# Retention outputs over two PSUM banks, projection blocks over two instead of three

## What was changed

The retention outputs of group k go to RB for even k and to PJ2 for odd k, and each waits for the copy of the group two before it instead of the one before it. The ring of all its users keeps PJ0 and PJ1 from the start; the switch from three to two banks at the start of attention, with its wait, goes away.

```diff
--- before.py
+++ after.py
@@ -346,6 +346,7 @@
         RB = top.enter_context(nc.psum_tensor("RB", [128, 512], F32))
         SP_ = [top.enter_context(nc.psum_tensor(f"S{i}", [128, 512], F32)) for i in range(2)]
         SR = [SP_[0], SP_[1], RB, PJ[2]]
+        RBS = [RB, PJ[2]]
         with ExitStack() as ps1:
             TPB = ps1.enter_context(nc.psum_tensor("TPB", [128, 2048], BF16))
         with ExitStack() as ps2:
@@ -847,9 +848,9 @@
 
         def tensor_program(te):
             n_pj = [0]
-            width = [3]
+            width = [2]
             filled = {}
-            holder = [None, None, None]
+            holder = [None, None]
 
             def bank(signal, reads=1):
 
@@ -925,17 +926,20 @@
                     te.wait_ge(s["sm"], (q * 4 + g + 1) * 2)
                     te.wait_ge(s["qg"], q * 4 + g + 1)
                     te.wait_ge(s["mb"], q * 4 + (2 if g < 2 else 4))
-                    te.wait_ge(s["re"], q * 4 + g)
+                    k = q * 4 + g
+                    if k >= 2:
+                        te.wait_ge(s["re"], k - 1)
+                    out_bank = RBS[k % 2]
                     for c4 in range(4):
                         c = g * 4 + c4
                         o0 = c4 * 128
-                        te.matmul(RB[:, o0:o0 + 128], qb[:, c * 128:(c + 1) * 128], pkvb[:, p * 128:(p + 1) * 128],
+                        te.matmul(out_bank[:, o0:o0 + 128], qb[:, c * 128:(c + 1) * 128], pkvb[:, p * 128:(p + 1) * 128],
                                   start=True, stop=False)
                         if c:
-                            te.matmul(RB[:, o0:o0 + 128], qg[:, c * 128:(c + 1) * 128],
+                            te.matmul(out_bank[:, o0:o0 + 128], qg[:, c * 128:(c + 1) * 128],
                                       Mb[:, (c - 1) * 128:c * 128], start=False, stop=False)
                         for hh in range(2):
-                            mm = te.matmul(RB[:, o0 + hh * 64:o0 + hh * 64 + 64],
+                            mm = te.matmul(out_bank[:, o0 + hh * 64:o0 + hh * 64 + 64],
                                            sd[g % 2][:, hh * 512 + c4 * 128:hh * 512 + (c4 + 1) * 128],
                                            vb[:, c * 128 + hh * 64:c * 128 + hh * 64 + 64], start=False,
                                            stop=(hh == 1))
@@ -1048,8 +1052,6 @@
                     te.wait_ge(s["rec"], 240)
                     te.wait_ge(s["sm"], 128)
                     te.wait_ge(s["re"], 64)
-                    te.wait_ge(s[holder[2][0]], holder[2][1])
-                    width[0] = 2
                 for e in range(66):
                     for f in ((e, e + 1) if e % 2 == 0 and e < 64 else ()):
                         ib, j = f // 16, f % 16
@@ -1575,7 +1576,7 @@
                     if k >= 4:
                         sc.wait_ge(s["rs"], k - 3)
                         sc.wait_ge(s[f"rst{k % 4}"], 16 * (k // 4))
-                    sc.copy(out=rst[k % 4], in_=RB[:, :]).then_inc(s["re"], 1)
+                    sc.copy(out=rst[k % 4], in_=RBS[k % 2][:, :]).then_inc(s["re"], 1)
 
                 yield
                 yield
```

## What the kernel has to compute

```python
# layer 1: retention with 16 heads of 64
qkv = layernorm(x) @ W_qkv                       # 1024 -> 3072
ret = einsum('bhtd,bhsd->bhts', q, k) * decay    # causal, decaying
r = ret @ v + (q @ past_kv) * 1024
x1 = x + group_norm(r)
# layer 2: attention with 8 heads, 5 experts each, gated
logits = layernorm(x1) @ [Ws | Wd]               # gates: top 3 of 5
q, k, v = gated sums over experts of x @ Wq, x @ Wkv   # 1024 -> 2560, 5120
out = softmax(q k^T / 8) v ;  y = x1 + gated sum of out @ Wo
```

## Baseline

| | before |
|---|---|
| time, median of 3 runs | 1747.97 us (1745.04 to 1802.23) |
| profiled execution, its own time | 1746.12 us |
| its span, slowest core | 1744.2 us |
| TensorE busy, share of the span | 1657.2 us, 95% |
| ScalarE busy | 997.2 us, 57% |
| VectorE busy | 1042.9 us, 60% |
| TensorE's waits for RB in the first 150 us | 1.2 us |
| TensorE's waits for a ring bank at L895, 150 to 660 us | 1.0 us (0.5 for kB, 0.5 for qB) |

### Profiler output for the unedited kernel

How to read it: one execution, slowest core, us unless ns; L and a number is a source line. 1 busy time by engine, 2 the same in 40 slices (tenths; PEclk the granted TensorE clock), 3 DMA queues, 4 the chain that set the end, 5 groups by cost and what they waited for, 6 DMA issues and landing times.

```text
span 1744.2 us, 50569 instructions; the slowest of 8 cores (1736.7 to 1744.2 us)
## 1 busy us (share of the span) xinstructions
PE 1657.2 (95%) x17609; PEld 1041.8 (60%) x17789; DVE 1042.9 (60%) x2117; ACT 997.2 (57%) x1819; POOL 916.1 (53%) x1164
## 2 busy tenths in 40 slices
PE   4999999998899999999999999999999999999988
PEld 3656656575666666665666666566556565556554
DVE  7565655677875444455555535556675666663567
ACT  4554545666630077767766655655655555666674
POOL 2133125767746777777777645544544444443332
PEclk9999999999999999999999999999999999999999
DMA  9799976999962355546645223222224323320636
GB/s 234 134 164 182 170 120 132 196 206 218 192 110 46 59 114 113 123 116 119 115 85 112 56 35 59 41 42 40 45 46 109 55 48 77 66 64 26 197 109 226
DMA packets 268281, 191.84 MB, mean 110 GB/s; under 512 B 201730, under 2 KB 242820, under 8 KB 268036
## 3 DMA queue, kind: packets, MB, share of 16 engines
q1 hardware_dynamic: 228132, 143.63, 36.3%
q0 software_dynamic: 39904, 44.96, 18.5%
HBM read 152.24 MB, written 41.94 MB: 111 GB/s over the span
## 4 chain that ended last, share of the span: by engine, by line
PE 76%; DVE 8%; issue 5%; ACT 5%; SPq 2%; POOL 2%; DMA 1%; DVEq 0%; ACTq 0%; POOLq 0%
PE PJ L1017 43%; PE PJ L895 8%; PE U L1075 6%; PE PJ L904 5%; PE S L1062 4%; ACT P L1705 3%; PE RB L1062 3%; PE PJ L1085 2%; DVE Mf L1213 2%; DVE prod L1364 1%; SPq L417 1%; PE PJ L1113 1%; DMA gnbB<-gnb 1%; DVE zs L1462 1%; PE S L920 1%
## 5 line engine op out<-in xcount | busy, mean ns | idle before, releaser
L1017 PE MATMUL PJ<-wF,xn 128*128 128x512 bf16 (+3 forms) x6043 | 887.6, 298 | 22.1 <-DVE prod L1364 8.6
L1017 PEld LDWEIGHTS PJ<-wF,xn 128*128 128x128 bf16 x6144 | 513.1, 98 | 342.6 <-issue 95.8
L1364 DVE TENSOR_TENSOR prod<-PJ,gatesf 128x512 bf16<-128x512 f32 (+3 forms) x768 | 348.9, 486 | 491.0 <-PE PJ L1017 488.0
L1705 ACT ACTIVATE P<-S,bias 128x512 bf16<-128x512 f32 x512 | 323.4, 683 | 404.8 <-PE S L1062 401.4
L750 POOL TENSOR_TENSOR acc<-prod 128x256 f32<-128x256 bf16 x192 | 131.3, 684 | 400.0 <-DVE prod L1364 398.5
L895 PE MATMUL PJ<-xn,wB 128*128 128x512 bf16 x972 | 233.3, 383 | 5.0 <-issue 2.0
L1075 PEld LDWEIGHTS U<-va,P 128*128 128x128 bf16 x4096 | 155.9, 98 | 40.9 <-issue 10.7
L1705 ACT ACTIVATE P<-PJ,bias 128x512 bf16<-128x512 f32 x256 | 178.3, 696 | 0.0
L1705 ACT ACTIVATE P<-RB,bias 128x512 bf16<-128x512 f32 x256 | 176.0, 687 | 0.0
L1075 PE MATMUL U<-va,P 128*128 128x65 bf16 x4096 | 168.1, 194 | 0.9 <-DVE oall L1428 0.9
L753 POOL TENSOR_TENSOR acc<-acc 128x256 f32<-128x256 f32 x192 | 141.1, 735 | 27.5
(11 more groups left out here) (124 smaller groups left out, 2058.5 us busy)
## 6 DMA issues: line engine op xcount, KB each, us to landing
xs<-x SPq DMA_DIRECT2D x51, 512.0 KB, 5.0
wF<-Wkv POOLq DMA_DIRECT2D x32, 640.0 KB, 9.8
x1d<-xs SPq DMA_DIRECT2D x32, 512.0 KB, 6.0
wB<-Wqkv POOLq DMA_DIRECT2D x48, 256.0 KB, 8.9
wF<-Wq POOLq DMA_DIRECT2D x16, 640.0 KB, 9.9
x1s<-x1d SPq DMA_DIRECT2D x17, 512.0 KB, 5.3
rr<-rd SPq DMA_DIRECT2D x32, 256.0 KB, 5.6
x1e<-x1d SPq DMA_DIRECT2D x15, 512.0 KB, 5.3
```

Of the source, the lines that this page charges most:

```text
L1017: mm = te.matmul(ps[:, o:o + c1 - c0], xn[b][:, a * T + t * 128:a * T + (t + 1) * 128], wF[kind][:, a * 640 + c0:a * 640 + c1], start=(a = ...
L1364: v.tensor_tensor(out=prod[gc % 3][:, i % 2 * 640 + c0:i % 2 * 640 + c1].rearrange("p (e j) -> p e j", j=64), in0=ps[:, o:o + c1 - c0].rea ...
L1705: sc.activation(out=P[f % 4][hh][:, :], in_=SR[(2 * k + hh) % 4][:, :], func=AF.Exp, bias=bias[:, b0 + hh:b0 + hh + 1], scale=0.125).then_ ...
```

## Timing with the edit

Slower: a run takes 1.2% more time than it did.

The changed kernel took 1763.59 us (median of 4 runs, 1759.6 to 1781.33), the kernel before 1746.59 us on the same chip: a ratio of 1.0123, 95% interval 1.0094 to 1.0153. It is slower, by 17 us in the medians. The forecast was 1751 us, 3 us slower.

What follows compares the result with a forecast made beforehand. The prediction took TensorE to bound the kernel, seldom waiting where the change acts. Its sum was 1748 - 8 (gain) + 12 (10 in retention, 2 in the first projection) = 1752 us; it forecast 1751 us, range 1741 to 1766.

Steps and rivals of the forecast that it cites:

- The gain is at most about 8 us: Retention outputs on TensorE: the second output bank removes waits for the copy freeing RB, 6.8 us plus 1.2 us early.
- such a conversion for the scores only: Time saved at the retention outputs may turn into the scores' wait for VectorE, 6.6 us already, making the gain less.
- 10 us in all: Retention with two ring banks: lost slack costs TensorE 5 us at normalization bursts and 5 us at long recurrence waits.
- the recurrence's half: ScalarE stands still for VectorE's recurrence 18 times, 27.3 us in all; unread blocks behind the long waits cost 5 us.
- The normalization's half: ScalarE's normalization pass and a retention copy delay block reads; about one in three bursts costs TensorE 0.3 us, 5 us together.
- some 48 bursts: One delay of ScalarE's block reads, a 1.24 us normalization pass plus 0.57 us copy, with each normalized tile of the stretch.
- The first projection alone should lose little; I give it 2 us.: First projection after retention: two banks cost 2 us, as later stages already run on two with 8.6 us of VectorE waits.

## Review

### Why the prediction was wrong

The measured outcome, 1746.6 to 1763.6 us, has one main cause: with two banks in the ring instead of three, TensorE has to wait wherever the reader of a bank, ScalarE or VectorE, is held up for longer than one block of matmuls takes. Putting only the ring at two banks, with the outputs left in RB, made the kernel as slow (1767.3 us, 1.0122 of before) as the whole change (1.0123). The loss arises in the second batch row, when the preparation of the attention layer and its first projection run beside retention: with the change in the first batch row alone the kernel took 1745.4 us, as before.

**"The gain is at most about 8 us", and the sum took the whole 8.** This step failed. The wait for a free RB did go, from 5.3 us to nothing on core 4 when the alternation was added to the two-bank ring. But the second half of retention became only 0.7 to 1.5 us shorter by it (median of the cores), less than two equal programs differ there, and the whole kernel 3 to 4 us faster in the means. The waits of the projection blocks and gate logits for ScalarE grew from 11.9 to 16.1 us on core 4 instead. ScalarE frees RB and the ring banks alike, one after the other in a fixed order, so a wait for it that is taken away at one bank comes back in part at the next. The prediction named such a conversion for the scores only, and then left it out of the sum.

**"10 us in all" for retention, half of it for the normalization passes, half for the waits on the recurrence.** The size was right: the two-bank ring alone cost 11.4 us in the second half of retention (232.9 to 244.3 us). The size of the recurrence's half was right too: with VectorE's recurrence short on both sides the loss of that stretch fell from 10.7 to 4.9 us, thus by 5.8 us. The slow clock, which the prediction did not have, is in these 5.8 us. The normalization's half was not found: with ScalarE's passes cut from 1.24 to 0.49 us on both sides, 11.5 us of loss remained, where two equal programs are up to 2.8 us apart, so that the right sum is in part luck. It also rested on a wrong count, of some 48 bursts: in the trace before, only 16 tiles have such passes between 110 and 520 us, two each. A third of 16 at 0.3 us each, as the prediction reckoned, makes 1.6 us and not 5. That waits stood behind these passes in the trace of the changed kernel (3.7 us of the gate logits, 6.0 us of the projection blocks for vB) showed who came last, not what could be gained. What the other 4.9 us of retention hang on is not settled.

**"The first projection alone should lose little; I give it 2 us."** This step failed. It lost 5.4 us (90.5 to 95.9 us), and with three banks given back for that stretch alone it took 90.5 us again and the kernel 1760.9 us. The argument was that attention already runs on two banks with few waits. But the same other work costs more here. On core 4 of the changed kernel a gate sequence on VectorE made TensorE wait 2.81 us and the group norm 1.41 us, in a stretch where TensorE has nothing but projection blocks. The gate sequences of the second batch row run in attention, and the longest wait behind one was 1.68 us there; the waits of projection blocks for VectorE's reads came to 6.9 us in the 1137 us of attention against 5.8 us here. There each projection block stands between attention's own products, which leaves VectorE more time between two reads; that this is the reason was not tested.

**The clock was not in the sum at all.** In the kernel before, a core spent 3.4 us between 250 and 640 us at a granted clock of one half (median of eight cores), in the changed one 17.1 us. Eight matmuls took 3.31 us then instead of 1.89 us. If all of that time had had work, the extra 13.7 us would cost half, 6.9 us, an estimate from these rows and an upper one. On core 4 each of the four falls came in or just behind a wait, of 2.30, 2.22, 3.93 and 2.81 us. With the recurrence short, which takes away the first three of these waits, the time at half clock was 3.4 us (median) both with three banks and with two. The Trainium skill, page "TensorE: Matmul & The Clock Gate", section "Part 1: The HAM clock gate", says that the gate passes either half or all of the clock pulses and chooses by how busy TensorE has been of late; the trace agrees within this stretch, where the records show 0.5 and 1.0 only.

So the sum would have been: two-bank ring 11.4 us in retention, 5.4 us in the first projection, the alternation -1 us by the stages or -3 to -4 us by the times: 13 to 16 us, with the slow clock inside these terms, against 16 to 17 us measured.

### What to carry to other kernels

Count a ring's depth against the longest thing its reader does between two reads, not against its mean load: here blocks of 1.9 us met a 5.3 us recurrence, and one bank less turned this into waits of up to 3.9 us, most of the long ones with a stretch of slow clock in or behind them. When one engine frees several banks in a fixed order, a wait for one of them is a wait for that engine; a second bank for one tenant, taken from another, moves a part of the wait, and here gave back 1 to 4 us where 8 us were forecast. Before a wait is credited in full, ask what the engine will meet next.

### What was not expected of the hardware

The granted clock fell to half, for 3.4 us or 6.8 us, in or just behind single waits of 2.2 to 3.9 us of an otherwise busy TensorE: on core 4 of the changed kernel at 404, 469, 500 and 534 us, where its waits ended at 403.7, 468.3, 501.6 and 534.1 us. The waits of 1.0 to 1.9 us in the same stretch of that core brought none. This is no fixed rule. On all eight cores of that execution 41 waits between 250 and 640 us were of 2 us or more, and 34 of them brought a fall; core 1 had one of 3.93 us that brought none. In the kernel before, core 4 fell at 296.8 us just behind a wait of 1.99 us, and core 7 at 500.2 us behind two of 0.95 and 1.11 us.

Cores 6 and 7 ran at 13/16 of the clock for the first 160 us of one execution while cores 4 and 5 of the same die did not (these two ran at 13/16 in the last 27 to 35 us of it); they took 1779.4 and 1778.5 us where the other six took 1750.5 to 1763.2 us.
